# Graph attention and routed experts in one program: block 1's rows moved to x's place, the third layer's weights loaded later, scatters issued four with a tile

**Profiler page.** The page is one execution under the profiler, slowest core; times in us unless marked ns, Lnnn a source line. Parts: engine busy times, 40 slices in busy tenths (PEclk is TensorE's granted clock), DMA queues, the critical chain, the costliest instruction groups (busy, mean ns, idle before and its releaser), DMA issues. The chain is left out here.

```text
span 2625.2 us, 63699 instructions
## 1 busy us (share of the span) xinstructions
PE 2067.7 (79%) x16848; PEld 1585.0 (60%) x16849; DVE 1712.3 (65%) x5628; ACT 1043.2 (40%) x3237; POOL 1785.9 (68%) x1823
## 2 busy tenths in 40 slices
PE   5547777777788778788888888888888877778886
PEld 4435555555556556566666666666666656667665
DVE  5546556566666666676777777777888886655332
ACT  3523233233333333333334344444565444544443
POOL 1067777777777777777777777777776555665654
PEclk9768888888888888898999899999999998988998
DMA  4573433434333344443443444443443365554544
GB/s 160 169 190 107 110 107 108 108 107 109 108 108 109 108 108 109 108 109 108 108 109 108 109 109 108 109 109 108 124 121 93 87 172 135 118 107 109 104 88 57
DMA packets 163840, 298.00 MB, mean 114 GB/s; under 512 B 40896, under 2 KB 102558, under 8 KB 163680
## 3 DMA queue, kind: packets, MB, share of 16 engines
q0 software_dynamic: 96384, 238.69, 36.0%
q1 hardware_dynamic: 53760, 52.01, 6.6%
q10 hardware_dynamic: 13568, 5.85, 0.8%
HBM read 250.47 MB, written 47.53 MB: 114 GB/s over the span
## 5 line engine op out<-in xcount | busy, mean ns | idle before, releaser
L804 POOL DMA_INDIRECT arena<-node_rows,column_data x1568 | 1490.4, 951 | 538.9 <-issue 474.7
L1253 PE MATMUL bank<-arena 128*128 128x260 f32 x3904 | 1058.6, 419 | 2.6 <-DVE arena L1821 2.6
L1253 PEld LDWEIGHTS bank<-arena 128*128 128x128 f32 x3904 | 784.6, 210 | 207.1 <-DVE arena L1821 87.5
L1821 DVE SCALAR_TENSOR_TENSOR arena<-bank,arena 128x512 f32<-128x512 f32 x976 | 664.2, 683 | 1.1 <-issue 1.0
L1788 DVE TENSOR_TENSOR_SCAN scan_ring<-flag_ring,bank 32x128 f32<-32x128 f32 x244 | 99.1, 406 | 449.4 <-PE bank L1304 434.4
L1776 DVE TENSOR_TENSOR arena<-bank,col_ring 128x512 f32<-128x512 f32 x488 | 325.8, 668 | 17.2 <-ACT col_ring L926 17.2
L1035 ACT ACTIVATE arena<-bank 128x1024 bf16<-128x1024 bf16 x244 | 249.8, 1024 | 219.4 <-PE bank L1278 219.4
L1028 ACT ACTIVATE acc<-acc,keep x976 | 260.5, 338 | 174.0 <-DVE acc L1862 103.0
L939 ACT ACTIVATE score_ring<-arena 128x32 f32 x244 | 63.0, 258 | 581.6 <-SPq L664 482.7
L836 POOL DMA_INDIRECT out_dram<-arena x108 | 170.8, 1581 | 157.7 <-DVE arena L1979 91.2
L1278 PE MATMUL bank<-ident_b,arena 128*128 128x128 bf16 x1952 | 211.5, 237 | 83.4 <-DVE arena L1776 80.2
(11 more groups left out here) (278 smaller groups left out, 2135.9 us busy)
## 6 DMA issues: line engine op xcount, KB each, us to landing
arena<-node_rows,column_data POOLq DMA_INDIRECT x1568
arena<-slot_rows SPq DMA_DIRECT2D x54, 260.0 KB, 3.1
node_rows<-acc SPq DMA_DIRECT2D x7, 910.0 KB, 10.2
arena<-in_x SPq DMA_DIRECT2D x7, 768.0 KB, 4.8
out_dram<-acc SPq DMA_DIRECT2D x7, 768.0 KB
ew<-in_L_ffn_expert_w SPq DMA_DIRECT2D x18, 256.0 KB
flag_rows<-ew SPq DMA_DIRECT2D x8, 512.0 KB, 8.2
flag_ring<-flag_rows ACTq DMA_DIRECT2D x244, 16.0 KB
```

The lines of the kernel that those rows point to most:

```text
L804: pool.indirect_dma_start(raw(g % SLOTS)[:, j * ROW:(j + 1) * ROW], None, node_rows, bass.IndirectOffsetOnAxis(ap=idx_tab[:, g * TILES + j ...
L1253: last = pe.matmul(bank[6 + v % 2][:, 0:ROW], onehot32(v)[:, j * P:(j + 1) * P], weighted(v)[:, j * ROW:(j + 1) * ROW], start=(j == 0), st ...
L1821: dve.scalar_tensor_tensor(parts[:, q, 0:HEAD_DIM], weight[:, q, :].to_broadcast([P, 2 * HEADS, HEAD_DIM]), CAP, rows[:, q, 0:HEAD_DIM], A ...
```

**Old kernel.**

| what | value |
|---|---|
| time before, median of three (range) | 2619.7 us (2618.44 to 2622.89) |
| profiled execution: its own time, its span | 2626.94 us, 2625.2 us |
| mean granted clock of TensorE | 0.901 |
| busy: PE, DVE, ACT, POOL | 2067.7, 1712.3, 1043.2, 1785.9 us |
| scatters into slot_rows from arena (L817) | 84, from 2158.3 to 2466.8 us |
| adds into out (L836) | 108, 170.8 us busy, 1581 ns each |

**Task.**

```
def _L0_gnn_ref(x, edge_index, W, att_src, att_dst, bias):
    h = (x @ W).reshape(N, HEADS, HEAD_DIM)
    e = leaky_relu(alpha_s[src] + alpha_d[dst], 0.2)
    m = segment_max(e, dst)
    ex = exp(e - m[dst])
    alpha = ex / (segment_sum(ex, dst) + 1e-16)
    return segment_sum(h[src] * alpha[:, :, None], dst).reshape(N, 256) + bias

def _L0_ffn_ref(features, ...):
    rh = relu(features @ router_w1 + router_b1)
    expert_logits = softmax(rh @ router_w2 + router_b2)
    top_w, top_i = top_k(expert_logits, 2)
    routing_weights = softmax(top_w)
    h1 = relu(features @ expert_w1[e] + expert_b1[e])
    h2 = relu(h1 @ expert_w2[e] + expert_b2[e])
    expert_out = h2 @ expert_w3[e] + expert_b3[e]
    return sum over the two chosen of expert_out * routing_weights

x = x + _L0_gnn_ref(_layernorm(x), ...)
x = x + _L0_ffn_ref(_layernorm(x), ...)
```

**Change tried.** Block 1's normalised rows get a place of their own in ew3 (where the x rows of blocks 0 to 2 had lain, and where the third layer's weights come later), and are written from step 231 on, when x has been added; block 2's are written in the steps where block 1's were. The third layer's weights are loaded behind tile 2 in SyncE's order, and TensorE alone waits for them, at its first use. Blocks 4 to 6 begin two tiles sooner. The og ring has four buffers instead of three. GpSimd issues all of block 2's scatters before the first add, then four of a block's scatters with each tile (4, 4, 4, 2), and the spare ones two with each.

```
--- before.py
+++ after.py
@@ -66,7 +66,7 @@
 NT = TILES_AT[-1]
 LONGEST = max(TILES_AT[i + 1] - TILES_AT[i] for i in range(STAGES))
 LAST_STAGE, SPACING = 11, 7
-RING = 8
+RING, OG = 8, 4
 assert UNROLL * 34 == NG + NW - 1 - 40
 LAST_LOOPED = UNROLL * 34
 
@@ -84,7 +84,9 @@
 assert all(NG - 1 + (b + 1) * BW - 1 < LAST_LOOPED + ROUTE_SPACING * b - 2 for b in range(ROUTED_FIRST))
 TURN_0 = 9
 
-AGAIN_AT = {STEPS - 2: (1, range(0, 3)), STEPS - 1: (1, range(3, BW)), STEPS: (2, range(0, 3)), STEPS + 1: (2, range(3, BW))}
+X_LEFT = LAST_LOOPED + ROUTE_SPACING * (ROUTED_FIRST - 1) + 5
+AGAIN_AT = {X_LEFT + 2 + t: (1, (t,)) for t in range(BW)}
+AGAIN_AT.update({STEPS - 2: (2, range(0, 4)), STEPS - 1: (2, range(4, BW))})
 SCALED_AT = {1: (0, 1), 2: (2, 3), 3: (4,), 4: (5, 6)}
 
 
@@ -107,7 +109,7 @@
 
 
 def first_tile_of(b):
-    return SPACING * (b - ROUTED_FIRST) - 3
+    return -3 if b == ROUTED_FIRST else SPACING * (b - ROUTED_FIRST) - 5
 
 
 def stages(k):
@@ -451,12 +453,12 @@
 
 
         YN = BW * RW
-        yn = [column_data[:, LIST * 2 * TILES - YN:LIST * 2 * TILES]] + [raw((NG + i) % SLOTS)[:, 0:YN] for i in range(3)]
+        yn = [column_data[:, LIST * 2 * TILES - YN:LIST * 2 * TILES]] + [ew3[:, 0:YN]] + [raw((NG + i) % SLOTS)[:, 0:YN] for i in range(3)]
         at = [raw_at + 3 * RAW]
         assert NG % SLOTS == 0
 
         def yn_of(b):
-            return 0 if b == 0 else 1 + (b - 1) % 3
+            return b if b < 2 else 2 + (b - 2) % 3
 
         def uses_of(i, b):
 
@@ -470,14 +472,14 @@
         ynt, rht = late(2 * BN), late(BN)
         xg = [late(2 * RW) for _ in (0, 1)]
         xt, h1t, h2t, gated_bias = ([late(2 * TT) for _ in (0, 1)] for _ in range(4))
-        og = [late(2 * TT) for _ in range(3)]
+        og = [late(2 * TT) for _ in range(OG)]
         gate_of = [late(2) for _ in range(RING)]
         name_of = [late(2).bitcast(i32) for _ in range(RING)]
 
 
         xrow = ew3[:, 0:BW * DIM]
-        ywin = [ew3[:, BW * DIM + i * DIM:BW * DIM + (i + 1) * DIM] for i in (0, 1)]
-        ywin_t, rwin_t = ew3[:, BW * DIM + 2 * DIM:BW * DIM + 3 * DIM], ew3[:, BW * DIM + 3 * DIM:BW * DIM + 3 * DIM + P]
+        ywin = [ew3[:, YN + i * DIM:YN + (i + 1) * DIM] for i in (0, 1)]
+        ywin_t, rwin_t = ew3[:, YN + 2 * DIM:YN + 3 * DIM], ew3[:, YN + 3 * DIM:YN + 3 * DIM + P]
 
         route = sb("route", 884)
         spots = {"route": 0, "waug": 0}
@@ -570,7 +572,7 @@
         p3_ex_in, p3_ex_out, p3_e2_in, p3_e2_out = (sem(f"p3_{n}") for n in ("ex_in", "ex_out", "e2_in", "e2_out"))
         moe_consts, moe_step, sums_set, both_set, rank_ps, pos_set = (
             sem(n) for n in ("moe_consts", "moe_step", "sums_set", "both_set", "rank_ps", "pos_set"))
-        scattered, lists_set, xg_in = sems("scattered", 4), sem("lists_set"), sems("xg_in", 2)
+        scattered, lists_set, xg_in = sems("scattered", 5), sem("lists_set"), sems("xg_in", 2)
         r_sum, r_scaled, r_ps, r_set, logits_read, ranks_read, x_added, yn_again, yn_named = (
             sem(n) for n in ("r_sum", "r_scaled", "r_ps", "r_set", "logits_read", "ranks_read", "x_added", "yn_again", "yn_named"))
         xt_ps, xt_set, h1_ps, h1_set, h2_ps, h2_set, o_ps, og_set = (
@@ -683,9 +685,7 @@
             for u in range(SLOTS):
                 relay(NG // SLOTS - 1, u, u < SLOTS - 1)
 
-            sp.wait_ge(p3_lg_ps, ROUTED_FIRST)
             sp.wait_ge(sums_set, ROUTED_FIRST * BW)
-            load_experts(ew3, e_w3)
 
             def store_block(b):
 
@@ -707,7 +707,7 @@
 
             def open_stage(i):
                 sp.wait_ge(lists_set, i + 1)
-                for place in range(4):
+                for place in range(5):
                     if uses_of(place, AFTER[i]):
                         sp.wait_ge(scattered[place], 16 * 2 * BW * uses_of(place, AFTER[i]))
                 if i == 0:
@@ -725,6 +725,10 @@
                     sp.wait_ge(meta_set, 2 * j - 2)
                 sp.nop(nofuse=True)
                 sp.dma_start(xg[j % 2], slot_rows[bass.ds(row, TT), :].rearrange("(p s) d -> p (s d)", s=2)).then_inc(xg_in[j % 2], 16)
+                if j == TILES_AT[1]:
+
+                    sp.wait_ge(p3_lg_ps, ROUTED_FIRST)
+                    load_experts(ew3, e_w3)
 
             for k in range(-4, NT):
                 for b in range(ROUTED_FIRST, NB):
@@ -811,7 +815,8 @@
                     pool.wait_ge(pos_set, b + 1)
                     if 0 < b < ROUTED_FIRST:
                         pool.wait_ge(yn_again, b * BW)
-                        pool.wait_ge(yn_named, b)
+                    if b == ROUTED_FIRST - 1:
+                        pool.wait_ge(yn_named, 1)
                 for n in which:
                     t = n % BW
                     pool.indirect_dma_start(slot_rows, bass.IndirectOffsetOnAxis(ap=pos_int[:, b * 2 * BW + n:b * 2 * BW + n + 1], axis=0),
@@ -834,26 +839,28 @@
                     pool.wait_ge(joined, 32 * j)
                 for s in range(2):
                     pool.indirect_dma_start(out, bass.IndirectOffsetOnAxis(ap=name_of[j % RING][:, s:s + 1], axis=0),
-                                            og[j % 3][:, s * DIM:(s + 1) * DIM], None, compute_op=ALU.add).then_inc(joined, 16)
+                                            og[j % OG][:, s * DIM:(s + 1) * DIM], None, compute_op=ALU.add).then_inc(joined, 16)
 
             scatter_rows(0, range(2 * BW))
             scatter_rows(1, range(2 * BW))
 
-            def pairs_at(j):
-
-                if j == 0:
-                    return range(0, 4)
-                if j < 4:
-                    return range(j + 3, j + 4)
-                return range(j + 1, j + 2) if j >= 6 else ()
+            ROWS = (NB - 2) * 2 * BW + SPARE_WINDOWS * EXPERTS
+
+            def rows_until(j):
+
+
+                rows = 2 * BW
+                for b in range(ROUTED_FIRST, NB):
+                    rows += max(0, min(4 * (j - first_tile_of(b) - 8), 2 * BW))
+                return rows + max(0, min(2 * (j - first_tile_of(NB - 1) - 12), SPARE_WINDOWS * EXPERTS))
 
             for j in range(NT):
-                for at in pairs_at(j):
-                    b, n = 2 + at // BW, 2 * (at % BW)
+                for at in range(rows_until(j - 1) if j else 0, rows_until(j)):
+                    b, n = 2 + at // (2 * BW), at % (2 * BW)
                     if b < NB:
-                        scatter_rows(b, range(n, n + 2))
-                    elif 2 * (at - (NB - 2) * BW) < SPARE_WINDOWS * EXPERTS:
-                        scatter_spares(range(2 * (at - (NB - 2) * BW), 2 * (at - (NB - 2) * BW) + 2))
+                        scatter_rows(b, (n,))
+                    else:
+                        scatter_spares((at - (NB - 2) * 2 * BW,))
                 add_tile(j)
 
 
@@ -1001,7 +1008,10 @@
                         gate_act(b)
                 if k in AGAIN_AT:
                     b, windows = AGAIN_AT[k]
-                    act.wait_ge(msg_set, 4 * (NG - SLOTS + b + NW - 1))
+                    if b == 1:
+                        act.wait_ge(sums_set, ROUTED_FIRST * BW)
+                    else:
+                        act.wait_ge(msg_set, 4 * (NG - SLOTS + 1 + NW - 1))
                     for t in windows:
                         normal_row(b, t, yn_row(b, t)).then_inc(yn_again, 1)
 
@@ -1051,7 +1061,6 @@
             gate_act(ROUTED_FIRST - 1)
 
 
-            act.wait_ge(weights_in, 16 * N_WEIGHTS)
             act.wait_ge(added, STEPS)
 
             def norm_act(b, windows):
@@ -1312,7 +1321,6 @@
             rank_beside(ROUTED_FIRST - 1, turned(STEPS + 2))
 
 
-            pe.wait_ge(weights_in, 16 * N_WEIGHTS)
 
             def turn_pe(b, groups):
 
@@ -1397,6 +1405,8 @@
                     j = k - 1
                     if j in TILES_AT:
                         pe.wait_ge(lists_set, TILES_AT.index(j) + 1)
+                    if j == 0:
+                        pe.wait_ge(weights_in, 16 * N_WEIGHTS)
                     e = pe.value_load(expert_list[0:1, j:j + 1], min_val=0, max_val=EXPERTS - 1)
                     if j >= 2:
                         pe.wait_ge(og_set, 2 * j - 2)
@@ -1642,7 +1652,9 @@
                 if b == NB - 1:
                     link(dve.tensor_tensor(at_b.rearrange("p (r t) -> p r t", r=2)[:, :, BW - 1], at_b.rearrange("p (r t) -> p r t", r=2)[:, :, BW - 1],
                                            fake_at, ALU.add))
-                if b == 0 or b >= ROUTED_FIRST:
+                if b == 1:
+                    dve.wait_ge(sums_set, ROUTED_FIRST * BW)
+                if b != ROUTED_FIRST - 1:
                     link(name_rows(b))
                 dve.tensor_copy(pos_int[:, b * 2 * BW:(b + 1) * 2 * BW], at_b).then_inc(pos_set, 1)
 
@@ -1862,14 +1874,10 @@
                     dve.tensor_tensor(acc_w, acc_w, bank[6 + u % 2][:, 0:ROW], ALU.add).then_inc(added, 1)
                 if type(it) is int:
                     route_dve(k)
-                    if k == STEPS:
```

(9 more changed lines are left out.)

**Effect.** Run time went down by 0.96%.

The changed kernel takes 2594.09 us (median of four runs, 2591.67 to 2604.30) against 2621.3 us before (median of four, 2618.44 to 2623.43): a ratio of 0.9904, 95% interval 0.9875 to 0.9933, so 27 us or 1.0% faster. The profiled execution is the longest of the four (2604.30 us); the other three lie between 2591.67 and 2595.22 us.

What follows compares the result with a forecast made beforehand. The prediction held the tile loop bound by TensorE's waits for loaded tiles and GpSimd's for finished ones, the chain of adds ending the run; -8 - 56 + 29 = -35 us, taken as -30, gave 2590 us, range 2572 to 2613.

Steps and rivals of the forecast that it cites:

- the 5 us that the forecast took off at the end: Tile loop: sum of -35 us taken as -30, as some early iterations stay bound by VectorE's and TensorE's routing work.
- Block 1's rows without a wait: Before the tile loop: block 1's scatters follow block 0's at once, about 11 us sooner, of which 8 are counted.
- The wait for the third layer's weights: First tile: its last matmul may wait for weights now loaded behind tile 2, so 8 of about 11 us count.
- Stalls, 56 of GpSimd's 91.2 us gone: Tile loop: sooner blocks, faster scatters and a fourth output buffer leave 35 of GpSimd's 91.2 us waiting for finished tiles.
- Longer tiles, 29 us on the path: Chain of adds: twelve tiles with four scatters take 8.9 us instead of 6.45, adding 12 x 2.4 = 29 us.
- The strongest rival: Stage starts: stalls come from VectorE's routing chain and stay, longer tiles add 29 us: 2640 us; slower given 0.07.

**Why the prediction was right, and which of its terms held.**

**The main cause.** Before, a block's 14 scatters were issued two with each tile over seven tiles and ended only about four tiles ahead of the first tile that reads them; that tile's load had to wait for the last of them, TensorE stood for the load, and in the chain of adds, which ends the run, a gap of 14 to 15 us stood at the start of a stage where an unbroken step takes 6.45. (At the last stage the late ones are the 12 spare scatters.) All five such gaps of the profile before (adds of tiles 13, 20, 27, 34 and 40) run back to a landing and a load like this one, of tile 37 (start us, us, what):

```profile
2465.54 1.00 POOL slot_rows L817
2466.84 2.44 DMA slot_rows<-arena,route
...
2470.13 3.23 DMA arena<-slot_rows
...
2473.41 1.11 PE bank L1389 x4
2474.52 5.81 PE bank L1366 x16
2480.33 1.74 PE bank L1407 x8
...
2483.25 1.60 POOL out_dram L836
```

The change gets the scatters done earlier in two ways, each of which is enough beside the rest of the change: with both undone the kernel takes 2623.3 us (ratio to before 1.0001, 0.9992 to 1.0011) and gaps of 14.65 to 15.22 us between adds stand at the starts of the last three stages; with the blocks alone sooner it takes 2596.6 us, with four scatters a tile alone 2601.5 us, with both 2594.1 us, and in none of these three is a gap of these starts over 9 us.

**The time.** 2590 us were forecast, in a range of 2572 to 2613, and 2594.1 us came. The direction and the reason hold. That the median came within 4 us is in part luck: the 5 us that the forecast took off at the end, for routing work in early tiles, came in about the same size from slower steps at tiles 35 to 46.

**Block 1's rows without a wait, counted as 8 us gained.** In the profile its scatters end 18 us sooner (the last is issued at 2158.8, before at 2176.87) and the first add starts 6.7 us sooner. Before, the load of tile 2 (at 2181.38) stood behind the last of them:

```profile
2176.87 3.64 DMA slot_rows<-arena,route
...
2181.38 2.71 DMA arena<-slot_rows
```

Now tile 2 is loaded at 2166.41, but the load of tile 3 stands behind VectorE's routing of block 3:

```profile
2165.93 2.03 DVE acc L1889
2167.98 2.03 DVE acc L1891
...
2171.71 2.03 DVE acc L1897
...
2174.44 1.71 DVE stats L1901 x5
...
2181.58 2.98 DMA arena<-slot_rows
```

The wait for the third layer's weights, for which the forecast took off 3 us, is not in this chain; the routing work of early tiles, which it named at the end, is. By itself the gain did not last: with only block 1's place, the later weights and the ring of four, the first add was 5.3 us sooner too, but the last only 1.5 us, and the median (2623.3 against 2622.0 us) not at all. In that profile a lead of 4.5 us reached tile 42 and shrank to 1.8 us by tile 47, where two adds took 5.3 and 4.8 us to land. What block 1's place is worth beside the other parts no run shows, as none put it back by itself.

**Stalls, 56 of GpSimd's 91.2 us gone.** By the gaps between adds, this held in size, though not all of it was late scatters. At the five stage starts (tiles 13, 20, 27, 34, 40) the gaps were 14.25 + 14.40 + 15.18 + 15.01 + 15.19 = 74.0 us and are 10.42 + 8.89 + 8.89 + 6.46 + 7.03 = 41.7 us, and three of these tiles carry 2.4 us each of their own four scatters: 32.3 + 7.2 = 39.5 us of stalls gone. Three more gaps (before tiles 6, 11 and 18: 10.60, 11.69 and 11.18 us, now 8.81, 9.03 and 8.82, with four scatters each) give 6.8 + 7.2 = 14 us. Together 53.5 us. These three had other causes: the first ended in an add that took 7.16 us to land, the other two in VectorE's routing of a block.

**Longer tiles, 29 us on the path.** In the profile of the changed kernel it is so: nine of the twelve tiles with four scatters take 8.8 to 9.1 us from add to add, with GpSimd at work all the time, and the other three more; 12 x 2.4 = 29 us. But the medians do not show it as a price that can be taken out again: with two scatters a tile, and five long tiles instead of twelve, the kernel took 2596.6 us, not 17 us less than 2594.1. In that kernel's profile the adds of tiles 0 to 20 took 161.5 us against 172.0, so 10.5 of the 17 us did come there; waits for VectorE's routing before tiles 9 and 16 took part of the rest. From tile 20 on it took 4.2 us longer, and its first add came 2.4 us later. Long tiles partly cover waits that stand there without them.

**Not in the sum.** From tile 35 to tile 46 the adds of the changed kernel start 7.05 us apart (2470.43 to 2548.00, eleven steps), from then on 6.35 us; before, they ran 6.4 us apart from tile 41 to the end. Against 6.45 us this gives back some 6 us in the profiled execution. It goes with the sooner blocks: the same step is 7.0 us in all three kernels that have them and 6.55 us in the one with four scatters a tile but the blocks at their old tiles. The parts, -53.5 + 29 + 6 = -18.5 us from the first add to the last, stand against 400.3 us in the profile after and 416.0 before, or -15.7, so some 3 us are assigned to nothing; with the 6.7 us ahead of the first add this makes the 22.4 us by which the last add starts sooner.

**The strongest rival**, that the stalls come from VectorE's routing chain and stay (2640 us), falls for the gaps at the starts of stages: with the routing of blocks 4 to 6 left at its old tiles and the scatters issued faster, they went and the kernel took 2601.5 us. In part it was right: VectorE's routing ended the gaps before tiles 11 and 18 of the kernel before, and holds the first add of the changed one.

**What to carry to other kernels.**

When a loop is paced by a serial chain (here adds that each wait for the last), look for the single gaps in that chain rather than at total waits, and follow one back: here a gap of 15 us was one late scatter, its landing, a load, and an engine that works in order and stood for that load with the next outputs still to be finished behind it. Producing the input a few steps earlier or faster removed it, and one of the two sufficed; a second remedy for the same gap added nothing that showed. A gain ahead of the loop can be lost further on (5.3 us at the first add were 1.5 us at the last), so it is tested before it is added to a sum.

**What the runs showed of the hardware.**

A stall costs more than its length. Where the gaps were left in, TensorE stood 10.4 us for tile 37 and then took 1.12 us for the transposes and 5.54 us for the next 16 matmuls, which take 0.60 to 0.66 and 3.46 to 3.62 us in a loop without stalls. The windows of that kernel (busy us and instructions of PE, PEld, DVE, ACT and POOL, then the granted clock, the DMA share and GB/s), first the tile after the wait, then the next one:

```profile
2469.00:2477.00 8.00, 7.98 (x27) 6.79 (x28) 0.00 (x0) 2.56 (x6) 0.43 (x1) 0.67 0.19 64
2477.20:2483.00 5.80, 5.80 (x29) 4.82 (x27) 2.25 (x8) 3.25 (x8) 3.80 (x3) 1.00 0.41 72
```

The granted clock is 0.67 over the first, partly at the lower level of 1.2 GHz, and 1.00 (2.4 GHz) over the second. The slow transposes and matmuls make up about 2.5 us of the 15 us gap. The Trainium skill's page "TensorE: Matmul & The Clock Gate", section "HAM oscillation — how this bites in real kernels", tells of the same: a wait for a DMA lowers the clock, and the tile behind it starts slow. The trace agrees.

An add into DRAM by indirect DMA did not always take the same time to land. In the changed kernel, the second add of a tile took 4.4 us from its issue to its landing while each step also loaded a tile, and 3.7 us when the loads had ended (start us, us, what, in the chain):

```profile
2498.38 1.57 POOL out_dram L841
2500.25 4.41 DMA out_dram<-arena
...
2567.03 1.54 POOL out_dram L841
2568.87 3.73 DMA out_dram<-arena
```

With blocks 4 to 6 at their old tiles the adds of tiles 35 to 46 started 6.55 us apart (2474.6 to 2546.6) and landed within 3.7 to 4.0 us (those from 2490 to 2530), beside tile loads as well, so it is not the loads as such. That it matters where in the step a load falls is a guess that no run here tried.
